# Moving the context combinations and the complex sums from GpSimd to VectorE, with a new order of the work on four engines

### What is the reference?

```python
x = x + tanh(g_xattn) * autocorr(layernorm(x), ctx, ctx)     # x, ctx: 4 x 512 x 256
x = x + tanh(g_ffn)   * moe(layernorm(x))

def autocorr(queries, keys, values):                          # 16 heads of 16
    q, k, v = queries @ Wq.T + bq, keys @ Wk.T + bk, values @ Wv.T + bv
    corr = irfft(rfft(q) * conj(rfft(k))).mean(-1)            # over the 16 of a head
    weights, delays = top_k(corr, 6)
    w = softmax(weights)
    out = sum over the six of w * v rolled by the delay
    return out @ Wo.T + bo

def moe(x):                                                   # top-1 of 8 experts
    probs = softmax(x @ router_w.T + router_b)
    top1 = argmax(probs)
    return (x @ expert_w[top1].T + expert_b[top1]) * max(probs)
```

### Which lines change?

The context combinations of batches 1 to 3, the sums of `correlate` and the rest of the sums of `convolve` go from GpSimd to VectorE; the scaling of the biases at frequency zero goes from VectorE to ScalarE. The programs of ScalarE, VectorE and TensorE get a new order: the later pair's `correlations(1)` stands directly behind its head sums, `ranks(0)` behind `back_to_time(2)`, and `turn_tokens(3)` and `logits(3)` ahead of the first blocks of round 0, with `ranks(1)` behind the first expert pair. On VectorE, `convolve(3)` now stands ahead of `router(0)`, `slots(0)` follows it directly, `router(1)` stands ahead of the blocks' final sums, and `slots(1)` behind the first of them.

```diff
@@ -365,22 +343,11 @@
 
             pool.memset(zero[:, :], 0.0).then_inc(s["zero_ok"], 1)
             weights_low(0)
-            context(pool, 1)
-            context(pool, 2)
             weights_low(1)
-            context(pool, 3)
-            correlate(0)
-            correlate(1)
             add_bias(0)
             add_bias(1)
-            correlate(2)
             add_bias(2)
-            convolve(0)
-            correlate(3)
-            convolve(1)
             add_bias(3)
-            convolve(2)
-            convolve(3)
             pool.wait_ge(s["cleared"], 96)
             pool.wait_ge(s["token_ok"], 2)
             sorted_tokens(0)
...
@@ -636,8 +609,12 @@
                 dve.tensor_tensor(m2[:, c, :, 0], a[:, :, 0], k[:, :, 1], ALU.mult).then_inc(s[done], 1)
                 dve.tensor_tensor(m2[:, c, :, 1], a[:, :, 1], k[:, :, 0], ALU.mult).then_inc(s[done], 1)
 
+            def spectra(m):
+                return m.rearrange("p c g r j -> p (c g) r j")
+
             def correlate(b):
 
+                dve.wait_ge(s["dc_ok"], 1)
                 wait(dve, "prod_ok", b - 1)
                 for c in range(C):
                     wait(dve, "k_ok", b, 2 * c + 2)
@@ -645,6 +622,13 @@
                     ends = k_sb[:, c].rearrange("p (g r j) -> p g r j", g=G, r=2)[:, 0, :, 0]
                     dve.tensor_tensor(q_dc[:, b % 2, c], ends, dc[:, 0, c], ALU.mult).then_inc(s["m_ok"], 1)
                     products(m1, m2, c, q_ps[c], k_sb[:, c], "m_ok")
+                m, n, o = spectra(m1[:, :, :, :, :]), spectra(m2[:, :, :, :, :]), spectra(prod[:, b % 2])
+                wait(dve, "sum_done", b - 2)
+                wait(dve, "m_ok", b)
+                dve.tensor_tensor(o[:, :, 0], m[:, :, 0], m[:, :, 1], ALU.add).then_inc(s["prod0_ok"], 1)
+                dve.tensor_tensor(o[:, :, 1], n[:, :, 1], n[:, :, 0], ALU.subtract).then_inc(s["prod0_ok"], 1)
+                wait(dve, "prod0_ok", b)
+                dve.tensor_tensor(prod[:, b % 2, :, 0, :, 0], m1[:, :, 0, :, 0], q_dc[:, b % 2], ALU.add).then_inc(s["prod_ok"], 1)
 
             def convolve(b):
 
@@ -656,9 +640,11 @@
                     products(n1, n2, c, wspec_ps[c], v_sb[:, b, c], "n_ok")
                 wait(dve, "n_ok", b)
                 wait(dve, "y_done", b - 2)
-                m = n2.rearrange("p c g r j -> p (c g) r j")
-                o = vprod[:, b % 2].rearrange("p c g r j -> p (c g) r j")
-                dve.tensor_tensor(o[:, :, 1], m[:, :, 1], m[:, :, 0], ALU.add).then_inc(s["vp0_ok"], 1)
+                m, n, o = spectra(n1), spectra(n2), spectra(vprod[:, b % 2])
+                dve.tensor_tensor(o[:, :, 0], m[:, :, 0], m[:, :, 1], ALU.subtract).then_inc(s["vp0_ok"], 1)
+                dve.tensor_tensor(o[:, :, 1], n[:, :, 1], n[:, :, 0], ALU.add).then_inc(s["vp0_ok"], 1)
+                wait(dve, "vp0_ok", b)
+                dve.tensor_copy(vprod[:, b % 2, :, 0, :, 0], n1[:, :, 0, :, 0]).then_inc(s["vp_ok"], 1)
 
             def correlation_spectra(r):
                 wait(dve, "sum_done", 2 * r + 1)
...
@@ -839,60 +819,62 @@
             x_statistics(0)
             x_roots(0)
             c_low(0)
-            dc_biases()
             x_combinations(0)
+            context(dve, 1)
             x_statistics(1)
             x_roots(1)
+            c_low(1)
             x_combinations(1)
-            c_low(1)
+            correlate(0)
+            context(dve, 2)
             x_statistics(2)
             x_roots(2)
-            correlate(0)
+            context(dve, 3)
+            correlate(1)
+            c_low(2)
             x_combinations(2)
+            c_low(3)
             x_statistics(3)
             x_roots(3)
-            correlate(1)
-            c_low(2)
-            x_combinations(3)
-            c_low(3)
             token_numbers()
             correlation_spectra(0)
             router_weights()
+            x_combinations(3)
+            split_biases()
             rank(0)
             weight_combinations(0)
             correlate(2)
             weights_low(0)
             convolve(0)
-            split_biases()
+            convolve(1)
             correlate(3)
-            convolve(1)
             correlation_spectra(1)
             rank(1)
+            weight_combinations(1)
             residual(0)
-            weight_combinations(1)
+            weights_low(1)
+            convolve(2)
+            residual(1)
             token_variances(0)
-            residual(1)
-            weights_low(1)
+            token_variances(1)
             token_roots(0)
-            token_variances(1)
             token_roots(1)
-            convolve(2)
+            convolve(3)
             router(0)
-            convolve(3)
             slots(0)
             probabilities(0)
             residual(2)
             token_variances(2)
+            token_roots(2)
             residual(3)
-            token_roots(2)
             token_variances(3)
+            token_roots(3)
+            router(1)
             blocks_final(0, 0)
-            token_roots(3)
-            blocks_final(0, 1)
-            router(1)
-            blocks_final(0, 2)
             slots(1)
             probabilities(1)
+            blocks_final(0, 1)
+            blocks_final(0, 2)
             for k in range(3, PAIRS):
                 blocks_final(0, k)
             for k in range(PAIRS):
...
@@ -546,29 +519,29 @@
             k_out(3)
             v_out(2)
             v_out(3)
+            exponentials(1)
             y_out(0)
-            exponentials(1)
             y_out(1)
+            weights_out(1)
             tokens_out(0)
             log_root(0, "var2_ok", "ln2_ok", "rs2_ok")
-            weights_out(1)
             tokens_out(1)
             log_root(1, "var2_ok", "ln2_ok", "rs2_ok")
+            y_out(2)
             router(0)
-            y_out(2)
+            y_out(3)
+            tokens_out(2)
             log_root(2, "var2_ok", "ln2_ok", "rs2_ok")
-            tokens_out(2)
-            y_out(3)
+            tokens_out(3)
+            log_root(3, "var2_ok", "ln2_ok", "rs2_ok")
             blocks_norm(0, 0)
             blocks_norm(0, 1)
+            blocks_out(0, 0)
             blocks_norm(0, 2)
-            blocks_out(0, 0)
-            log_root(3, "var2_ok", "ln2_ok", "rs2_ok")
-            tokens_out(3)
             blocks_out(0, 1)
+            router(1)
             blocks_norm(0, 3)
             blocks_out(0, 2)
-            router(1)
             for k in range(3, PAIRS):
                 if k + 1 < PAIRS:
                     blocks_norm(0, k + 1)
...
@@ -1123,14 +1105,15 @@
             c_spectrum(2)
             v_spectrum(0)
             c_spectrum(3)
-            x_spectrum(2)
+            x_spectrum(2, (0,))
             router_means()
             head_sums(0)
+            x_spectrum(2, (1,))
             head_sums(1)
             correlations(0)
             k_spectrum(2)
+            q_spectrum(2)
             turn_weights(0)
-            q_spectrum(2)
             v_spectrum(1)
             weight_spectrum(0)
             x_spectrum(3)
@@ -1141,38 +1124,38 @@
             v_spectrum(2)
             head_sums(2)
             v_spectrum(3)
+            head_sums(3)
+            correlations(1)
             output_spectrum(0)
-            head_sums(3)
             back_to_time(0)
-            correlations(1)
+            turn_weights(1)
             output_spectrum(1)
+            weight_spectrum(1)
             turn_tokens(0)
-            turn_weights(1)
+            spread_weights(2)
             back_to_time(1)
-            weight_spectrum(1)
             logits(0)
-            spread_weights(2)
             turn_tokens(1)
+            output_spectrum(2)
             logits(1)
+            spread_weights(3)
+            back_to_time(2)
             ranks(0)
-            spread_weights(3)
-            output_spectrum(2)
-            back_to_time(2)
             output_spectrum(3)
             turn_tokens(2)
             back_to_time(3)
             logits(2)
+            turn_tokens(3)
+            logits(3)
             first = experts_of_blocks(0)
             turn_blocks(0, 0)
             turn_blocks(0, 1)
             experts(0, 0, first)
-            turn_tokens(3)
+            ranks(1)
             turn_blocks(0, 2)
             experts(0, 1, first)
-            logits(3)
             turn_blocks(0, 3)
             experts(0, 2, first)
-            ranks(1)
             for k in range(3, PAIRS):
                 if k + 1 < PAIRS:
                     turn_blocks(0, k + 1)
```

More of the change, by code:

```diff
@@ L317, in weights_low @@
                 pool.tensor_tensor(w_lo[:, n], w_raw[:, n + 1], f32(w_hi[:, n]), ALU.subtract).then_inc(s["wlo_ok"], 1)
[L319 to L339, removed]
             def add_bias(b):
@@ L487, in output_bias, with dc_biases @@
                 act.mul(part["bo"], part["bo"], tg[:, 0:1]).then_inc(s["bo_ok"], 1)
+            def dc_biases():
+                act.wait_ge(s["small_in"], 16)
```

(18 more changed lines are left out.)

### What does the profiler show before the change?

One profiled execution on the slowest core, in us unless ns is written; L12 is line 12 of the kernel. 1 busy time (PEld: TensorE's weight loads), 2 busy tenths in 40 slices (PEclk: granted clock), 3 DMA queues, 4 the chain that ended last, 5 costly groups with the idle time before them and its releaser, 6 DMA issues. The chain is left out here.

```text
span 232.1 us, 2691 instructions
## 1 busy us (share of the span) xinstructions
PE 182.0 (78%) x876; PEld 142.7 (61%) x876; DVE 121.2 (52%) x331; ACT 71.7 (31%) x157; POOL 89.8 (39%) x89
## 2 busy tenths in 40 slices
PE   8964997979949999999399669973679980189950
PEld 8934774869236667884287648863569960078840
DVE  2599689892156299003767769826025930004330
ACT  2350507377051422310221102041553610466200
POOL 0279254164300735600000113670033177777772
PEclk9997999999799999999978556998589997559996
DMA  6998930006999000000000000126501023962321
GB/s 224 358 310 269 329 165 0 0 0 166 181 137 208 0 3 0 0 0 3 1 0 0 0 0 0 66 99 205 163 30 63 0 102 106 319 231 90 113 107 52
DMA packets 23309, 23.80 MB, mean 103 GB/s; under 512 B 5088, under 2 KB 20960, under 8 KB 23040
## 3 DMA queue, kind: packets, MB, share of 16 engines
q1 hardware_dynamic: 21088, 17.57, 27.9%
q0 software_dynamic: 2208, 6.07, 7.2%
HBM read 13.57 MB, written 10.06 MB: 102 GB/s over the span
## 5 line engine op out<-in xcount | busy, mean ns | idle before, releaser
L1108 PE MATMUL bank<-ew_raw,m 128*128 x120 | 33.2, 408 | 0.0
L1089 PE MATMUL bank<-small,x_f 128*128 128x128 f32 x60 | 11.2, 315 | 19.7 <-ACT x_f L503 14.7
L1108 PEld LDWEIGHTS bank<-ew_raw,m 128*128 128x128 f32 x120 | 22.6, 208 | 2.6
L337 POOL TENSOR_TENSOR vprod<-cc 128x512 f32<-128x512 f32 x4 | 6.5, 1615 | 45.3 <-DVE cc L637 45.3
L363 POOL DMA_INDIRECT out_dram<-early x15 | 14.4, 961 | 21.4 <-DVE early L835 17.5
L1089 PEld LDWEIGHTS bank<-small,x_f 128*128 128x128 f32 x60 | 8.0, 161 | 22.3 <-issue 21.1
L350 POOL DMA_INDIRECT sorted_x<-x_rows,index x16 | 15.5, 971 | 14.8 <-issue 10.7
L835 DVE SCALAR_TENSOR_TENSOR v_sb<-bank,v_sb 128x256 f32<-128x256 f32 x15 | 6.6, 480 | 26.7 <-PE bank L1108 26.6
L327 POOL TENSOR_TENSOR prod<-m 128x512 f32<-128x512 f32 x4 | 5.5, 1374 | 30.8 <-DVE m L637 30.8
L1029 PE MATMUL bank<-w_raw,vprod 128*128 128x256 f32 x64 | 17.3, 432 | 0.0
L1039 PE MATMUL bank<-ctx_sb,inv 128*128 128x256 f32 x64 | 15.5, 398 | 1.4 <-ACT ctx_sb L465 1.4
(11 more groups left out here) (168 smaller groups left out, 386.4 us busy)
## 6 DMA issues: line engine op xcount, KB each, us to landing
sorted_x<-zero SPq DMA_DIRECT2D x4, 960.0 KB, 11.6
ctx_sb<-ctx_dram SPq DMA_DIRECT2D x4, 512.0 KB, 6.3
x_rows<-x_dram SPq DMA_DIRECT2D x4, 512.0 KB, 8.5
ew_raw<-ew_dram SPq DMA_DIRECT2D x1, 2048.0 KB, 9.0
early<-sorted_x SPq DMA_DIRECT2D x3, 520.0 KB, 4.7
v_sb<-sorted_x SPq DMA_DIRECT2D x3, 520.0 KB, 5.6
inv<-inv_table_dram SPq DMA_DIRECT2D x1, 1024.0 KB, 9.1
w_raw<-wqk_dram SPq DMA_DIRECT2D x1, 512.0 KB, 7.3
```

Source lines behind the costliest of these rows:

```text
L1089: mm = nc.tensor.transpose(block_ps[:, (n % 2 * C + c) * P:(n % 2 * C + c + 1) * P], normed[:, k % SLOTS, (n % 2 * C + c) * P:(n % 2 * C + ...
L1108: mm = matmul(ps, halves[k % SLOTS][:, (n % 2 * C + c) * P:(n % 2 * C + c + 1) * P], w, start=False, stop=(c == C - 1))
```

### What were the times without the change?

| what | value |
|---|---|
| median of three runs | 233.43 us |
| the profiled execution's own time | 233.97 us |
| its span in the trace | 232.1 us |
| TensorE busy (share of the span) | 182.0 us (78%) |
| VectorE busy | 121.2 us (52%) |
| ScalarE busy | 71.7 us (31%) |
| GpSimd busy | 89.8 us (39%) |
| TensorE waiting for ScalarE's normalised rows (L1089 for L503), in all | 14.7 us in 2 waits, longest 10.8 us |

### What was expected?

The prediction took GpSimd's row of 34 indirect DMAs from round 1's first scatter to set the end. About 6 us from round 1's idle time and a net 5 us from round 0, together 11, gave 222 us, range 214 to 229.5.

### Faster or slower?

The kernel now needs 4.3% less time.

| | before | after |
|---|---|---|
| median of four runs | 233.86 us (233.27 to 236.66) | 224.33 us (223.22 to 225.75) |
| ratio, 95% interval | | 0.957 (0.947 to 0.968) |
| span of the profiled execution | 232.1 us | 223.9 us |
| TensorE, VectorE, ScalarE, GpSimd busy | 182.0, 121.2, 71.7, 89.8 us | 181.0, 128.1, 73.1, 59.9 us |

The change takes 9.5 us off the median and 8.2 us off the profiled span. The changed kernel was not timed again beside them. So the ratios of the experiments have wide intervals, their times are compared with 224.33 us with care, and the traces are compared by their own rows.

A forecast was written before the change was run, and what follows sets the result against it.

The forecast's parts named there:

- What sets the end: GpSimd from round 1's first scatter: 34 indirect DMAs take 43 of the remaining 47.3 us, so the end follows that scatter.
- The 6 us from round 1's idle time: GpSimd before round 1's first scatter: ranks(1) earlier brings slots some 9 us earlier, removing 6.5 us of idle time, estimate 6 us.
- The 5 us from an earlier round 0: Round 0's first scatter, at 146.41 us: faster VectorE combinations, earlier correlations and slots(0) behind the ranks leave a net 5 us.
- The later part of that step: VectorE before round 0's scatters: slots(0) directly behind the ranks, counted within the net 5 us.
- Ending the later pair's correlations earlier: TensorE's attention part: ending the pair's correlations earlier, counted within the net 5 us at round 0's first scatter.
- The total: Whole kernel: the gains at both rounds' first scatters together take off about 11 us, giving 222 us.
- The rival of the prediction: VectorE becomes what TensorE waits for in each batch: round 0's scatters 10 us later, about 238 us; chance of slower 0.08.

### Why was the prediction right, and where it was not?

**The main cause of the gain is the late order**: the later pair's tokens are turned and their logits made ahead of the first expert blocks, and their ranks directly behind the first expert pair. The kernel before with that part alone took 227.5 us, 0.967 of the kernel before, and the distance from the first scatter of round 0 to that of round 1 fell from 38.4 to 30.7 us. The changed kernel with that part alone undone took 232.5 us (0.989) and had 38.5 us between the two. Before it was 233.9 us, and after the whole change 224.3 (0.957), with 30.0 us between the two.

**What sets the end** was read rightly. GpSimd issues 34 indirect DMAs at 0.96 + 0.30 us each from the first scatter of round 1 to the end. After the change the first scatter stood at 175.47 us and the rest took 48.4 us, 1.1 more than before, because GpSimd now waits 1.53 and 0.77 us for the first blocks of round 1. So the end follows that scatter nearly one for one, as predicted, less a small toll. The row of issues is not alone in this: the experts of round 1 on TensorE start 16.5 us behind the same scatter (201.26 us before, 191.92 us after), and the chain that ended last runs on them until 222.8 us before and 210.2 us after, and on GpSimd only from there. Both hang on that scatter, and no run slowed one of them alone.

**The 6 us from round 1's idle time** was the right mechanism, undersized. The idle time of 6.47 us went to 0.30. But the distance from round 0's first scatter to round 1's fell by 8.4 us. The output of the third and fourth block of round 0, which GpSimd issues ahead of the second scatters, came 3.2 us earlier too (172.94 in place of 176.10 us), which is 2.2 us nearer to round 0's first scatter; with the 6.2 us of idle time that makes the 8.4. Of the 2.2 us, 1.8 are there already at the output of the first block (23.0 in place of 24.8 us behind that scatter). The late order also puts ScalarE's copy of the first turned blocks ahead of its normalising of the third pair, and TensorE's wait for that copy fell from 1.79 to 0.81 us. The prediction counted the idle time and not this.

**The 5 us from an earlier round 0** is the step that failed. The first scatter of round 0 moved by 0.9 us. The first half of the step was right: VectorE did not become the bottleneck, an uncontested combination took 0.42 us, TensorE's 4.49 us wait at the start vanished, none of its waits for VectorE between 16 and 56 us was over 1.66 us, and the correlations of the first pair ended 7.8 us earlier. This lead was then lost to one contest. The splitting of the expert biases, three VectorE instructions, had been put ahead of the first pair's rank, and GpSimd's four output bias adds, now with nothing between them but a wait for the scaled bias ahead of the first, ran at the same time; before, two of them had run from 55.54 us on, while VectorE waited for the correlations, and the others at 77.73 and 94.11 us. The three took 7.2 us in place of the 1.3 us that they take without company, TensorE waited 6.44 us, and its granted clock between 69 and 74 us was 0.50, the 1.2 GHz level, where it had been 1.00 in the kernel before. With the adds held back until the third batch's product sums and nothing else changed, the three took 1.3 us, the first scatter came at 138.67 us in place of 145.47, which is 7.7 us ahead of the kernel before, and the kernel took 218.0 us. With the bias splitting moved back behind the first convolution it took 220.6 us. With the adds held only until the rank was done, the slow instructions were the next four, and it took 225.2 us. So the contest with GpSimd that the change removed at the start came back, for 9.7 us, at a more sensitive place; the prediction had weighed the moved contexts and sums, and not the adds that stayed.

**The later part of that step**, the slots of round 0 directly behind the ranks, worked and was paid for. The first scatter came 5.5 us behind the ranks, where it had been 10.8. But the ranks now stand behind the third batch's return to time and ran at 139.93 us in place of 135.64, though TensorE had been 1.4 us ahead at the third batch's head sums (89.86 in place of 91.30 us). No run put this part back alone, so what each half is worth stays open.

**Ending the later pair's correlations earlier** was counted as part of those 5 us, and no gain from it is shown. With them put back behind the first batch's return to time the kernel took 222.8 us, and the first scatter came at 142.93 us, 2.5 us earlier than in the changed kernel. Directly behind the head sums they ran at a mean granted clock of 0.68 (5.29 us), behind the other matmuls they took 3.62 us.

**The total**, 11 us predicted and 9.5 us measured, came out close because two of its terms missed in opposite directions: 8.4 in place of 6, and 0.9 in place of 5, less the toll of 1.1. So the nearness of the total is in part luck.

**The rival of the prediction**, a slower kernel because VectorE with its new work becomes what TensorE waits for, was wrong in its reason. A batch's two product sums take 0.69 + 0.68 us there, and with the adds away TensorE was busy for 19.2 of the 20 us from 52 to 72 us. VectorE's busy time grew by 6.9 us (121.2 to 128.1), not by the some 16 us of new work that the prediction estimated, in part because what it already did got shorter beside an idle GpSimd (1.48 to 0.42 us for one of the first combinations). Moving the work is worth little in the changed kernel (the kernel with the late order undone is 0.6 us shorter in its span than the kernel before), because the lead it makes is lost to the adds.

### What carries over to other kernels?

When an end is set by one engine's row of issues, look for the first issue of the last row, and then for the small operations of that chain (turn, logits, ranks) that stand in program order behind large work that does not need them. When work is taken off an engine, what is left on it moves together and can start earlier: place it by a wait, beside instructions of the other engine that it does not slow, and follow the whole chain, since holding it back by too little only moves the wait to the next instructions.

### What did the runs show of the hardware?

Which VectorE instructions GpSimd's adds slow was sharper than expected. Beside the adds, those whose two tensor inputs were both in SBUF took about as long as one add (2.4 us): `keep<-w_raw,last,keep` of 32x512 took 2.26 us in place of 0.74, `wc<-wt` of only 128x64 took 2.41 us in place of 0.21, `vprod<-cc` 2.53 in place of 0.69. Those with PSUM and one SBUF tensor kept their time: the product `cc<-bank,v_sb` of 128x512 took 0.68 us, and the rank's `keep<-bank,top` 0.72 (at 65.96 us in the changed kernel, where the adds ran until 66.83). The Trainium skill, page "SBUF — State Buffer", section "Who interferes with whom", states that a VectorE instruction with two SBUF inputs contends with a GpSimd instruction that reads SBUF, and that the port pair they share is an exclusive lock. These rows agree. The same section says that a `tensor_scalar` can take both port pairs and contend when its operands meet the conditions for that, though it has one tensor input; here `early<-early` took 2.32 us beside the adds and 0.35 us without them, which agrees too. So in these rows the cost does not go with the size of the VectorE instruction: four small ones, 0.6 us from start to end, became 8.6 us.

The same adds took 9.67, 10.25, 9.30 and 9.81 us in the changed kernel and in the three with an edit at this place: about 2.4 us each, whichever VectorE instructions ran beside them.

TensorE's 6.44 us of waiting was paid beyond itself: the matmul pairs behind it took 1.05 us in place of 0.62 until 74 us, at a granted clock of 0.50 in place of 1.00.
